# ScalarE's order between scores: AV copies on VectorE, later row passes, a split maximum, q in another bank, later w1 loads

### What is the reference?

```python
qkv = x @ Wqkv.T                       # split into q, k, v, 16 heads of 64, 8 chunks of 256
scores = einsum("bhnqd,bhnkd->bhnqk", qc, kc) * scale
scores = scores * lam[None, :, :, None, :]
attn = softmax(scores, axis=-1)
out = einsum("bhnqk,bhnkd->bhnqd", attn, vc)
x = layernorm(x + out @ Wout.T + bout)
probs = softmax(xf @ Wr.T, axis=-1)
h = gelu(xf @ W1[7] + b1[7]); y = (h @ W2[7] + b2[7]) * probs[:, 7:8]
x = layernorm(x + y)
```

### What was edited?

It changes six things. AV copies from u = 12 on go from ScalarE to VectorE. The row pass of the first layer norm (`ln1_act`) goes from the even step's end to the next odd step's end for the first ten tiles, with its transpose one step later; `rstd_rows` goes behind the first two exponentials. The maximum of the even unit is taken in two parts, and the first two exponentials wait for the first part only. From g = 8 on, q is made in the bank of `tr_ps` and copied out behind the even unit's exponentials. w1 is asked for one part at a time, at steps 50 to 64, and the second eight parts when the last transposed probabilities have landed.

```diff
--- before.py
+++ after.py
@@ -42,6 +42,7 @@
   + tuple(f"zf_in{i}" for i in range(4)) + tuple(f"zf_st{i}" for i in range(4)) + tuple(f"out{i}" for i in range(4))
 
 U_DMA = 12
+Q_TR = 8
 WO_HS = [23 + 2 * w for w in range(16)] + [55, 57, 59, 61, 63, 64, 65, 66]
 WO_BY_HS = {i: w for w, i in enumerate(WO_HS)}
 WO_IN_B6 = (20, 22)
@@ -49,7 +50,8 @@
 LN1_HS = [WO_HS[2 * t + 1] + 1 for t in range(12)]
 LN1_BY_HS = {i: t for t, i in enumerate(LN1_HS)}
 LOADS_BY_HS = {i + 3: t + 6 for t, i in enumerate(LN1_HS) if t + 6 < NT}
-X1_BY_HS = {i + 1: t for t, i in enumerate(LN1_HS)}
+X1_BY_HS = {i + (2 if t < 10 else 1): t for t, i in enumerate(LN1_HS)}
+ROWS_BY_HS = {i + (1 if t < 10 else 0): t for t, i in enumerate(LN1_HS)}
 
 SLOT = [(t + 2) % 6 for t in range(NT)]
 TURN = [SLOT[:t].count(SLOT[t]) for t in range(NT)]
@@ -70,7 +72,7 @@
         TR_USERS.append(("t", i - 4))
     if not odd:
         if g < NP:
-            B6_USERS.append(("q", g))
+            (B6_USERS if g < Q_TR else TR_USERS).append(("q", g))
             B7_USERS.append(("k", g))
     else:
         if g == 0:
@@ -314,6 +316,12 @@
             e.wait_ge(sem[f"z_st{SLOT[t]}"], 16 * TURN[t])
         e.dma_start(xa(t), rows(x_d, t)).then_inc(sem[f"xr_in{SLOT[t]}"], 16)
 
+    def q_done(e, g, what):
+        if g < Q_TR:
+            e.wait_ge(sem["b6_" + what], B6_AT[("q", g)])
+        else:
+            e.wait_ge(sem["tr_" + what], TR_AT[("q", g)])
+
     def xt_load(e, s, n):
 
         o = (s % 2) * 4096 + n * 1024
@@ -371,14 +379,13 @@
             if x_chunk_at(i) is not None:
                 s, n = x_chunk_at(i)
                 if n == 0:
-                    e.wait_ge(sem["b6_mm"], B6_AT[("q", 8 * (s - 2) + 7)])
+                    q_done(e, 8 * (s - 2) + 7, "mm")
                     e.wait_ge(sem["b7_mm"], B7_AT[("k", 8 * (s - 2) + 7)])
                 xt_load(e, s, n)
             if i in LN1_BY_HS and i < 65:
                 nmr_1(e, LN1_BY_HS[i])
             if i >= 50 and not odd and i < 66:
-                w1_load(e, i - 50)
-                w1_load(e, i - 49)
+                w1_load(e, (i - 50) // 2)
             if 0 <= u < NU:
                 e.wait_ge(sem["rc"], u + 1)
                 for j in range(4):
@@ -395,6 +402,10 @@
                 add_bout(e, 12)
         for t in range(13, 16):
             add_bout(e, t)
+        b, v = pt_at(63)
+        e.wait_ge(sem[f"pt{b}"], v)
+        for f in range(8, 16):
+            w1_load(e, f)
 
         for t in range(12, 16):
             nmr_1(e, t)
@@ -413,7 +424,7 @@
         elif f % 2:
             e.wait_ge(sem["b7_mm"], B7_AT[("k", 24 + f // 2)])
         else:
-            e.wait_ge(sem["b6_mm"], B6_AT[("q", 24 + f // 2)])
+            q_done(e, 24 + f // 2, "mm")
         e.dma_start(w1h[:, w1_place(f):w1_place(f) + 1024],
                     bass.AP(w1_d, f * 128 * 1024, [[1024, 128], [1, 1024]])).then_inc(sem[f"w1_in{f % 16}"], 16)
 
@@ -462,14 +473,18 @@
 
         def q_unit(g):
             s, p = divmod(g, 8)
-            b6_bank(("q", g))
+            q_ps = b6_ps[:, :] if g < Q_TR else y_ps[0]
+            if g < Q_TR:
+                b6_bank(("q", g))
+            else:
+                tr_bank(("q", g))
             if s == 0:
                 e.wait_ge(sem[f"wq{p}"], 16)
             for cc in range(8):
                 if s and p == 0 and cc % 2 == 0:
                     xt_ready(s, cc // 2)
-                i = mm(b6_ps[:, :], wqkvT[:, p * 1024 + cc * 128:p * 1024 + cc * 128 + 128], xT_at(s, cc, 0, 512), cc == 0, cc == 7)
-            i.then_inc(sem["b6_mm"], 1)
+                i = mm(q_ps, wqkvT[:, p * 1024 + cc * 128:p * 1024 + cc * 128 + 128], xT_at(s, cc, 0, 512), cc == 0, cc == 7)
+            i.then_inc(sem["b6_mm" if g < Q_TR else "tr_mm"], 1)
 
         def zeros(n):
             for _ in range(n):
@@ -574,7 +589,7 @@
             i.then_inc(sem["b6_mm" if w in WO_IN_B6 else "b7_mm"], 1)
 
         def score_pair(g):
-            e.wait_ge(sem["b6_out"], B6_AT[("q", g)])
+            q_done(e, g, "out")
             e.wait_ge(sem["b7_out"], B7_AT[("k", g)])
             if g:
                 e.wait_ge(sem["ex"], 2 * g)
@@ -774,13 +789,13 @@
         for i in range(HS):
             g, odd = divmod(i, 2)
             u = i - 2
-            if i in LN1_BY_HS and i != 65:
+            if i == 67:
                 rstd_rows(e, LN1_BY_HS[i])
             if i == 67:
                 for n in range(3):
                     gelu(e, n)
             if 0 <= u < NU:
-                e.wait_ge(sem["mx"], u + 1)
+                e.wait_ge(sem["mx"], u // 2 * 3 + (3 if u % 2 else 1))
                 if u >= U_DMA + 4:
                     b, v = pt_at(u - 4)
                     e.wait_ge(sem[f"pt{b}"], v)
@@ -790,12 +805,14 @@
                     e.wait_ge(sem["rc"], u - 1)
                 exp_part(e, u, 0)
                 exp_part(e, u, 1)
+            if i in LN1_BY_HS and i < 65:
+                rstd_rows(e, LN1_BY_HS[i])
             if i == 14:
                 av_out(e, 4)
             if odd and 0 <= u < NU:
                 exp_part(e, u, 2)
                 exp_part(e, u, 3).then_inc(sem["ex"], 1)
-            if not odd and 0 < g < NP:
+            if not odd and 0 < g < Q_TR:
                 q_out(e, g)
             if odd:
                 if g == 0:
@@ -803,24 +820,20 @@
                 if g + 1 < NP:
                     v_out(e, g + 1)
             if not odd and 0 <= u < NU:
+                e.wait_ge(sem["mx"], u // 2 * 3 + 2)
                 exp_part(e, u, 2)
                 exp_part(e, u, 3).then_inc(sem["ex"], 1)
+            if not odd and Q_TR <= g < NP:
+                q_out(e, g)
             if 0 <= u - 2 < U_DMA and (u - 2) % 2 and i != 13:
                 av_out(e, (u - 2) // 2)
-            if not odd and i >= U_DMA + 8 and i < 66:
-                av_out(e, (i - 8) // 2)
-            if i == 65:
-                av_out(e, 29)
-            if i == 66:
-                av_out(e, 30)
             if i == 65:
                 rstd_rows(e, LN1_BY_HS[i])
             if i == 67:
                 gelu(e, 3)
                 gelu(e, 4)
-                av_out(e, 31)
-            if i in LN1_BY_HS:
-                ln1_act(e, LN1_BY_HS[i])
+            if i in ROWS_BY_HS:
+                ln1_act(e, ROWS_BY_HS[i])
         for n in range(5, 64):
             gelu(e, n)
         e.wait_ge(sem["rsm"], 2)
@@ -882,10 +895,11 @@
                             bias=nm[:, b:b + 1], scale=1.0, accum_out=sm[:, b:b + 1])
 
     def q_out(e, g):
-        e.wait_ge(sem["b6_mm"], B6_AT[("q", g)])
+        q_done(e, g, "mm")
         if g >= 4:
             e.wait_ge(sem["sc_mm"], 2 * (g - 4) + 2)
-        e.mul(qT[:, (g % 4) * 512:(g % 4) * 512 + 512], b6_ps[:, :], 0.125).then_inc(sem["b6_out"], 1)
+        e.mul(qT[:, (g % 4) * 512:(g % 4) * 512 + 512], b6_ps[:, :] if g < Q_TR else y_ps[0], 0.125).then_inc(
+            sem["b6_out" if g < Q_TR else "tr_out"], 1)
 
     def v_out(e, m):
         n, tt = divmod(m, 4)
@@ -911,7 +925,7 @@
         if s >= 2 and p == 0:
             e.wait_ge(sem["b7_mm"], B7_AT[("wo", 8 * (s - 2) + 7)])
         o = (s % 2) * 4096 + p * 512
-        e.copy(aoT[:, o:o + 512], av_ps[:, :]).then_inc(sem["av_out"], 1)
+        (e.copy if 2 * g < U_DMA else e.tensor_copy)(aoT[:, o:o + 512], av_ps[:, :]).then_inc(sem["av_out"], 1)
 
     def x1_rows(e, t):
         e.wait_ge(sem[f"zf_in{t % 4}"], 16 * (t // 4 + 1))
@@ -938,6 +952,10 @@
                 row_max(e, u + 1)
             if 0 <= u - 2 < U_DMA:
                 pt_out(e, u - 2)
+            if not odd and i >= U_DMA + 8 and i < 66:
+                av_out(e, (i - 8) // 2)
+            if i == 65:
+                av_out(e, 29)
             if not odd:
                 if g < NP:
                     k_out(e, g)
@@ -954,6 +972,8 @@
                 z1_half(e, WO_BY_HS[i])
             if i in WO_BY_HS:
                 z1_stats(e, WO_BY_HS[i])
+        av_out(e, 30)
+        av_out(e, 31)
         for w in range(24, 32):
             z1_half(e, w)
             z1_stats(e, w)
@@ -973,9 +993,13 @@
 
     def row_max(e, u):
         e.wait_ge(sem["sc_mm"], u + 1)
-        e.tensor_reduce(nm[:, (u % 2) * 4:(u % 2) * 4 + 4],
-                        ap(sc_ps, 2048, 128, 0, (u % 2) * 1024, (256, 4), (1, 256)),
-                        AX.X, ALU.max, negate=True).then_inc(sem["mx"], 1)
+        if u % 2:
+            e.tensor_reduce(nm[:, 4:8], ap(sc_ps, 2048, 128, 0, 1024, (256, 4), (1, 256)),
+                            AX.X, ALU.max, negate=True).then_inc(sem["mx"], 1)
+        else:
+            for hh in range(2):
+                e.tensor_reduce(nm[:, hh * 2:hh * 2 + 2], ap(sc_ps, 2048, 128, 0, hh * 512, (256, 2), (1, 256)),
+                                AX.X, ALU.max, negate=True).then_inc(sem["mx"], 1)
 
     def lam_spread(e, g):
```

### Where does the old version spend its time?

The page is one execution under the profiler, slowest core; times in us unless marked ns, Lnnn a source line. Parts: engine busy times, 40 slices in busy tenths (PEclk is TensorE's granted clock), DMA queues, the critical chain, the costliest instruction groups (busy, mean ns, idle before and its releaser), DMA issues.

```text
span 772.6 us, 12277 instructions; the slowest of 8 cores (755.5 to 772.6 us)
## 1 busy us (share of the span) xinstructions
PE 730.6 (95%) x3835; PEld 336.1 (44%) x3835; DVE 318.0 (41%) x643; ACT 316.6 (41%) x819; POOL 214.8 (28%) x396
## 2 busy tenths in 40 slices
PE   8999999999999486999999999999999999999996
PEld 3655444444444132444444444444444444444443
DVE  1576665665656244054000233434000000677775
ACT  6677767667766255522443411111333344000001
POOL 9345765565566356201302100000400000000000
PEclk9999999999999879999999999999999999999999
DMA  9999975787699989122967755544770000255543
GB/s 156 169 167 206 194 132 125 142 168 149 129 157 148 83 191 220 49 82 72 211 127 105 127 151 164 152 152 143 172 145 1 1 0 1 58 161 161 148 150 114
DMA packets 103839, 100.11 MB, mean 130 GB/s; under 512 B 75488, under 2 KB 75744, under 8 KB 103776
## 3 DMA queue, kind: packets, MB, share of 16 engines
q1 hardware_dynamic: 88656, 69.70, 39.1%
q0 software_dynamic: 14832, 28.84, 24.9%
q10 hardware_dynamic: 288, 0.79, 0.3%
HBM read 85.15 MB, written 25.17 MB: 143 GB/s over the span
## 4 chain that ended last, share of the span: by engine, by line
PE 81%; ACT 6%; DMA 4%; issue 3%; DVE 3%; SPq 2%; POOL 1%; ACTq 0%; DVEq 0%; POOLq 0%
PE b_ps L441 32%; PE sc_ps L441 31%; PE av_ps L441 10%; PE tr_ps L441 8%; ACT pex L880 5%; DMA pts<-pex 4%; DVE nm L976 2%; SPq L301 1%; DVE bns L1015 1%; PE tr_ps L603 1%; POOL pex L386 1%; ACT x1bf L848 1%; ACT qT L888 1%; SPq L292 0%; DVE rr L952 0%
## 5 line engine op out<-in xcount | busy, mean ns | idle before, releaser
L441 PE MATMUL sc_ps<-x1T,w1h 128*128 128x512 bf16 x1024 | 224.9, 381 | 0.0
L441 PEld LDWEIGHTS sc_ps<-x1T,w1h 128*128 128x128 bf16 x1024 | 100.3, 98 | 122.0 <-issue 3.0
L386 POOL TENSOR_SCALAR pex<-pex,rr 128x256 bf16<-128x256 bf16 x256 | 117.9, 481 | 122.2 <-DVE rr L952 122.1
L880 ACT ACTIVATE pex<-sc_ps,nm 128x256 bf16<-128x256 f32 x256 | 119.0, 489 | 58.7 <-DVE nm L976 42.2
L441 PE MATMUL b_ps<-xT,wqkvT 128*128 128x512 bf16 x512 | 119.1, 383 | 0.3 <-ACT vtok L901 0.2
L976 DVE TENSOR_REDUCE nm<-sc_ps 128x4 f32<-128x1024 f32 x64 | 74.9, 1212 | 7.4 <-PE sc_ps L441 7.4
L875 ACT ACTIVATE hT<-sc_ps,cst_sb 128x512 bf16<-128x512 f32 x64 | 43.8, 687 | 74.9 <-PE sc_ps L441 74.7
L441 PEld LDWEIGHTS b_ps<-xT,wqkvT 128*128 128x128 bf16 x512 | 47.5, 98 | 61.1 <-issue 11.0
L441 PE MATMUL b_ps<-wqkvT,xT 128*128 128x512 bf16 (+2 forms) x288 | 58.8, 349 | 3.9 <-ACT qT L888 3.9
L441 PE MATMUL b_ps<-woT,aoT 128*128 128x512 bf16 x256 | 60.3, 379 | 0.3 <-ACT qT L888 0.3
L441 PE MATMUL b_ps<-w2h,hT 128*128 128x512 bf16 x256 | 56.6, 379 | 0.0
(11 more groups left out here) (129 smaller groups left out, 762.9 us busy)
## 6 DMA issues: line engine op xcount, KB each, us to landing
z1d<-xring SPq DMA_DIRECT2D x18, 512.0 KB, 3.7
w1h<-w POOLq DMA_DIRECT2D x32, 256.0 KB, 5.3
w2h<-w POOLq DMA_DIRECT2D x32, 256.0 KB, 16.8
xres<-z1d SPq DMA_DIRECT2D x16, 512.0 KB, 5.3
xring<-z1d SPq DMA_DIRECT2D x16, 512.0 KB, 5.0
z1d<-xres SPq DMA_DIRECT2D x14, 512.0 KB, 3.8
xring<-x SPq DMA_DIRECT2D x10, 512.0 KB, 5.0
wqkvT<-wqk POOLq DMA_DIRECT2D x16, 256.0 KB, 27.8
```

Of the source, the lines that this page charges most:

```text
L386: k = e.tensor_scalar(q, q, rr[:, (u % 2) * 4 + j:(u % 2) * 4 + j + 1], 1.0, ALU.mult, ALU.mult)
L441: return e.matmul(out, lhsT, rhs, start=start, stop=stop, skip_group_check=True)
L880: return e.activation(pex[:, (u % 4) * 1024 + j * 256:(u % 4) * 1024 + j * 256 + 256], sc_ps[:, (u % 2) * 1024 + j * 256:(u % 2) * 1024 + ...
```

### What were the times without the change?

| what | before |
|---|---|
| time, median of 3 | 765.71 us (761.48 to 777.21) |
| profiled execution | 774.21 us, span 772.6 us (core 4) |
| spans of the 8 cores | 755.5 to 772.6 us |
| TensorE (PE) busy | 730.6 us, 95% |
| VectorE (DVE) / ScalarE (ACT) / GpSimd (POOL) busy | 318.0 / 316.6 / 214.8 us |
| DVE maximum of one unit (line 976) | 64 times 1212 ns |
| ACT exponential, one of four per unit (line 880) | 256 times 489 ns, and 220 ns for its sum |
| DMA issues of w1 | 32 of 256 KB each |

### Did it help?

Faster: a run takes 3.0% less time than it did.

The changed kernel takes 741.79 us, median of 4 runs (739.29 to 744.71), against 767.07 us for the kernel before in the same comparison. The ratio is 0.9695, 95% interval 0.9624 to 0.9766: faster by 3.0%.

A forecast was written before the change was run, and what follows sets the result against it. TensorE was taken as the bound, busy 730.6 of 772.6 us. From 765.7, less 8.5 (waits on exponentials), 3.2 (q's bank), 2.5 (late w1, quiet core) and 4.5 (disturbed core), it gave 747 us, between 738 and 758.

The forecast's parts named there:

- The waits on exponentials and on q's bank: TensorE in the attention stage: nearly all waits before scores go, minus 8.5 us; q in its own bank, minus 3.2 us.
- How much room the pieces leave: ScalarE's chain in layer-norm pairs: about 2.5 us taken out or started earlier, against 0.74 to 1 us of waiting.
- The w1 term: Loads beside the attention stage's transposes: asking later gives minus 2.5 us on the quiet core, 4.5 us more in the sum.
- disturbed core: A core whose transposes come late, as core 4 (12.83 us wait): gains some 5 us more, 4.5 in the sum.
- The 15 us before the weights are wanted: End of the attention stage: half the w1 loads move behind the last transpose, weights not wanted for some 15 us.
- The way to lose that was named: Faster pairs press transposes together, the 12.83 us wait comes every run, VectorE's order delays k: 783 us; slower 0.03.
- VectorE's new order: VectorE in the attention stage: feared to delay k in the slower case; otherwise the copies it gets cost nothing.

### Why was the prediction right in its direction and two mechanisms, and where its sum was short?

**What the measured gain is made of.** The time fell from 767.07 to 741.79 us (ratio 0.9695, 0.9624 to 0.9766). The main cause is the later request for w1, the feed-forward weights: put alone on the kernel before, it gave 754.48 us (ratio 0.9816, 0.9773 to 0.9859), and taken out of the changed kernel it left 761.81 us (0.992, 0.988 to 0.9959). The second is ScalarE's shorter path between scores: 0.8% without the late loads, and with them 1.2%, or 754.48 - 741.79 = 12.7 us by medians of two comparisons. The late loads are the larger part either way, 1.8% alone and 2.2% on top of the rest.

**The waits on exponentials and on q's bank: right.** The forecast set TensorE's waits before scores (10.6 us on core 1, a quiet core) and on the PSUM bank that q leaves (3.4 us) at a gain of 11.7 us, with 2 us kept at the end of the stage. On that core one wait of 1.2 us before scores is left and none on q that the list shows. The pairs with a layer-norm tile fell from 9.37 to 8.11 us, the length of a pair without one, and ten such pairs make 12.5 us, near the 12.7 us of the medians; the ratios give some 9 us.

**How much room the pieces leave: wrong.** The forecast set 2.5 us taken out of ScalarE's chain against 0.74 to 1 us of waiting, which would leave over 1 us to spare. With the row pass of the first layer norm alone put back the kernel took 750.89 us and waited 10.1 us before scores; with the AV copies and the undivided maximum put back it took 749.67 us; with q's old bank and place of copy 746.60 us. None of these three could be spared. In one pair with a tile, on core 4 of the changed kernel, the reserve is about 0.4 us: the last exponential ends at 180.74 + 0.23 = 180.97 us and the next scores start at 181.54 us, less some 0.15 us that a release took in the kernel before. In the next pair with a tile it is 0.15 us (197.47 to 197.77 us, less the same). One reason is that the two small layer-norm operations (0.29 and 0.20 us) used to run while ScalarE waited for the maximum, behind 2.80 us of idle time, and now stand between the exponentials (at 177.17 us); the forecast left them out.

**The w1 term: right in its mechanism, too small.** The forecast put the later request at 2.5 us for a quiet core and 4.5 us more for a disturbed one, 7 us. Alone it measured 768.9 - 754.48 = 14.4 us, twice that. The part of a quiet core was nearly right: core 1's span went from 755.5 to 751.7 us, 3.8 us. The mis-sized step is the disturbed core: some 10.6 us of the 14.4 in place of 4.5. The disturbance went altogether: in that run all eight cores ended between 750.3 and 753.8 us, where the kernel before had 755.5 to 772.6 us, and no core's exponentials waited for a transpose. With 14.4 in place of 7 and the 11.7 for the rest, the sum from the 765.7 us that the forecast started from would be 739.6 us, against 741.79.

**The 15 us before the weights are wanted: less in practice.** The forecast had the weights wanted some 15 us behind the last transpose and counted no cost for asking late. But GpSimd has additions to do before it comes to the eight late parts of w1. On core 0 of the changed kernel it asks for the first at 281.14 us, and the first product that needs one starts at 287.47 us, 6.3 us later. The eight loads took 3.9 to 18.8 us to land. TensorE waited 3.3 us for one of them, until 296.14 us, and the granted clock was 0.75 in 290 to 300 us. That core was the slowest of its execution, 743.2 us against 736.8 to 738.9 us for the others. Core 6 waited 1.3 us in this way, the other six cores not at all. A request ahead of these additions was not run.

**Why the transposes were late.** The loads are issued by GpSimd and the DMA transposes of the probabilities by SyncE. Yet two loads per pair instead of one in the changed kernel went with a DMA share of 1.25 instead of 0.97 in the stretch of 220 to 260 us on core 1, and a longest transpose of 16.9 instead of 7.4 us from issue to landing. This agrees with the Trainium skill, page "DMA: Bandwidth & Descriptors", section "Issuing engines are not separate DMA queues": transfers started by different engines run on the same 16 DMA engines and interleave. That the loads themselves count, and not GpSimd's 1.1 us of issuing them ahead of the scaling that each transpose needs, was tested: with two loads behind the scaling the kernel still took 759.07 us. That issuing may be a small part of it stays open, since the intervals of the two ratios overlap (0.9822 to 0.9978 here, 0.988 to 0.9959 with the loads ahead of the scaling). What the two kinds of transfer share inside the DMA engines or the memory was not separated.

**The way to lose that was named.** The forecast's strongest way to end slower was that faster pairs press the transposes together. It exists: with the old w1 and all the rest of the change, the exponentials' waits on transposes rose to 7.6 to 23.8 us over the eight cores, from 0 to 16.5 us, and of the gain of 3.0% only 0.8% was left. It did not come, because the same change asks for half of the loads later and spreads the others. VectorE's new order did not delay k in the way feared: no wait on k's copy is in TensorE's list.

**The clock.** On core 4 of the kernel before, the granted clock was 0.50 from 265 to 275 us, within and right after a wait of TensorE of 13.7 us, and 0.83 in the mean of 260 to 300 us; after the change this mean was 1.00. The eight score products right behind the wait took 1.04 us, where eight take 0.61 us at a granted clock of 1.00. Core 4's span fell by 35.1 us; 23.3 us of that are waits on exponentials (24.5 to 1.2), 3.8 us waits on q (4.2 to 0.4), 2.8 us waits on transposes (4.6 to 1.8). The other 5.2 us hold, among other things, the products that ran at 1.2 instead of 2.4 GHz; they were not measured apart.

### What carries over to other kernels?

When a stage ends at different times on different cores, look at their transfers before the engines' order: here loads of weights for the next stage, asked for during the transposes, cost 1.8% of the time, and the waits of the engine chain 1.2% on top. A late request has a price of its own: see when it is really issued and when its first byte is used, here 6.3 us apart. A chain of small operations between two releases adds up piece by piece, so count also what moves into it, and take what may run late (a row pass) out to where the engine idles. A faster order and fewer loads beside the transposes belong together: the order alone gave 0.8%, the late loads alone 1.8%, both 3.0%.

### What did the runs show of the hardware that was not expected?

A copy of 128x512 from PSUM with a cast is not faster on VectorE than on ScalarE. The rows of the AV copy (min/median/max in ns), before and after, core 4:

```profile
L914 ACT CAST aoT<-av_ps x32: 577/602/608, 36.8 to 317.0; 128x512 bf16<-128x512 f32 x32
```

```profile
L928 DVE CAST aoT<-av_ps x26: 664/679/692, 88.8 to 281.3; 128x512 bf16<-128x512 f32 x26
```

The Trainium skill, page "Trainium Architecture — The Big Picture", section "The five engines, in one table", has VectorE up to about three times faster than ScalarE per element in simple arithmetic. This copy out of PSUM shows nothing of that, 679 against 602 ns, and the measurement decides: what the move can give is ScalarE's time, not a quicker copy. The move was not run by itself.

The maximum in two parts costs more than in one: 2 x 679 = 1358 ns against 1214 ns, on an engine with idle time in this stage (29.26 us busy of 40 on core 4). With two w1 loads asked for in each pair behind the scaling and none later, two cores of one execution ran undisturbed (738.4 and 740.3 us) while the others, with the same loads, ended up to 17.6 us later (756.0 us). What decides that between cores was not tried.
